# Attention A's opening: where GpSimd subtracts and clears, where the stacked rows lie, and in which order ScalarE rounds and sums

## The diff under test

Four things are changed. GpSimd waits, ahead of the third of its subtractions for the first half of the weights, until VectorE has rounded the second half. GpSimd clears the value buffer `vg` behind the subtractions for `Wv` and `Wo` instead of ahead of them. The 16 partitions that one stacking transfer writes are no longer adjacent: slot s of a group takes partitions s, s+4, s+8, ... of the group's 64, in place of 16s to 16s+15; the two rows of the maxima move to slot 3 in the same way. ScalarE rounds each rotated group ahead of the sum of a feed-forward weight, not behind it.

```diff
--- before.py
+++ after.py
@@ -34,7 +34,7 @@
 HALF = DH // 2
 MROWS = 2
 PIECE = 2
-KROWS = 3 * DH
+SLOTS = 4
 PIECES = H // PIECE
 DIRECT = 3
 RG = P // 2
@@ -290,16 +290,16 @@
 
         def stack_row(eng, g, s, slot, a):
 
-            at = RG * (g % 2) + slot * DH
-            eng.dma_start((qs, ks)[s][at:at + DH, g // 2, :, :].rearrange("p h t -> p (h t)").bitcast(F32),
+            at = RG * (g % 2) + slot
+            eng.dma_start((qs, ks)[s][at:RG * (g % 2 + 1):SLOTS, g // 2, :, :].rearrange("p h t -> p (h t)").bitcast(F32),
                           parts[64 * s:64 * (s + 1), g, a]).then_inc(stack_in[g], 16)
 
         def max_rows(eng, q):
 
             k, g = divmod(PIECE * q, GH)
-            at = RG * (k % 2) + KROWS
+            at = RG * (k % 2) + SLOTS - 1
             eng.wait_ge(p1_red, 3 * PIECE * (q + 1))
-            eng.dma_start(qs[at:at + MROWS, k // 2, g:g + PIECE, :].rearrange("p h t -> p (h t)").bitcast(F32),
+            eng.dma_start(qs[at:at + SLOTS * MROWS:SLOTS, k // 2, g:g + PIECE, :].rearrange("p h t -> p (h t)").bitcast(F32),
                           mT[:, :]).then_inc(m_in[q], 16)
 
         @block.sync
@@ -389,12 +389,10 @@
 
             for i, (kind, y, m) in enumerate(WQK):
                 pool.wait_ge(wq_hi[0], i + 1)
+                if i == 2:
+                    pool.wait_ge(wq_hi[1], 3)
                 pool.tensor_tensor(of_groups(big_lo, 0, kind, y), wqk_of(0, m), of_groups(big_hi, 0, kind, y).bitcast(F32),
                                    ALU.subtract).then_inc(wq_lo[0], 1)
-            pool.memset(vg[:, :, :, :], 0.0).then_inc(vg_pad, 1)
-            pool.wait_ge(vg_pad, 1)
-
-            pool.memset(vg[:, :, :, DH:DH + 1], 1.0).then_inc(vg_pad, 1)
             pool.wait_ge(wa_hi, 1)
             pool.wait_ge(wq_lo[1], 3)
             pool.tensor_tensor(wv_lo[:, :, :].rearrange("p k c -> p (k c)"), wv_raw,
@@ -402,6 +400,10 @@
             pool.wait_ge(wa_hi, 2)
             pool.tensor_tensor(woa_lo[:, :, :].rearrange("p k c -> p (k c)"), woa_raw,
                                woa_hi[:, :, :].rearrange("p k c -> p (k c)").bitcast(F32), ALU.subtract).then_inc(wa_lo, 1)
+            pool.memset(vg[:, :, :, :], 0.0).then_inc(vg_pad, 1)
+            pool.wait_ge(vg_pad, 1)
+
+            pool.memset(vg[:, :, :, DH:DH + 1], 1.0).then_inc(vg_pad, 1)
 
             pool.memset(mrow[:, :, :].bitcast(F32), 0.0).then_inc(mrow_zero, 1)
             pool.wait_ge(ident_in, 16)
@@ -569,10 +571,10 @@
             act.wait_ge(woa_in, 16)
             act.activation(woa_hi[:, :, :].rearrange("p k c -> p (k c)"), woa_raw, ACT.Copy).then_inc(wa_hi, 1)
             for g in range(NG):
+                act.wait_ge(pj_rot, g + 1)
+                act.activation(parts[:, g, 0].bitcast(F32R), rot[:, g % 2, 1], ACT.Copy).then_inc(pj_hi, 1)
                 if g < 3:
                     sum_weights(g)
-                act.wait_ge(pj_rot, g + 1)
-                act.activation(parts[:, g, 0].bitcast(F32R), rot[:, g % 2, 1], ACT.Copy).then_inc(pj_hi, 1)
             act.wait_ge(as_tot, 1)
             act.activation(total[:, :], bank[TR_BANK][:, 0:3], ACT.Copy).then_inc(tot_out, 1)
             act.wait_ge(vg_pad, 2)
```

## The program it belongs to

```python
# x: (4, 512, 256)
x = x + attn_a(layernorm(x)); x = x + ffn(layernorm(x))
x = x + attn_b(layernorm(x)); x = x + ffn(layernorm(x))

def attn_a(x):
    q = concat([heads(x @ Wq_sem.T), rope(heads(x @ Wq_geo.T))])
    k = concat([heads(x @ Wk_sem.T), rope(heads(x @ Wk_geo.T))])
    v = heads(x @ Wv.T)
    scores = where(causal, q @ k.T / sqrt(16), min)
    return merge(softmax(scores) @ v) @ Wo.T

def quantize(w):                  # of w1, w2, w3 in ffn
    gamma = mean(abs(w))
    return clip(round(w / (gamma + 1e-8)), -1, 1)
```

## Where the time went without the edit

| | |
|---|---|
| median of 3 runs | 271.74 us (271.29 to 272.64) |
| profiled execution, its own time | 273.18 us |
| spans of its eight cores | 267.2, 271.0, 269.4, 269.1, 270.4, 267.6, 269.6, 269.4 us |
| mean granted TensorE clock of each core | 0.995, 0.983, 0.983, 0.982, 0.983, 1.000, 0.983, 0.983 |
| TensorE, matmuls | busy 249.3 us, 92% of the slowest core's span |
| VectorE / ScalarE / GpSimd | busy 70% / 60% / 53% |
| DMA | 16.82 MB, mean 62 GB/s |

### One profiled run, no edit

The page is one execution under the profiler, slowest core; times in us unless marked ns, Lnnn a source line. Parts: engine busy times, 40 slices in busy tenths (PEclk is TensorE's granted clock), DMA queues, the critical chain, the costliest instruction groups (busy, mean ns, idle before and its releaser), DMA issues.

```text
span 271.0 us, 4996 instructions; the slowest of 8 cores (267.2 to 271.0 us)
## 1 busy us (share of the span) xinstructions
PE 249.3 (92%) x1720; PEld 211.6 (78%) x1720; DVE 190.4 (70%) x485; ACT 161.8 (60%) x331; POOL 142.7 (53%) x143
## 2 busy tenths in 40 slices
PE   7589999999988798798899999999999999998894
PEld 6468868766556587588799998999989999996593
DVE  6579498889936675726684988769697787843643
ACT  7267207776738246017785869476775858772341
POOL 8651497100001880543867869885997857343200
PEclk9979999999999999979999999999999999999998
DMA  6977999200071054000000403005040000000001
GB/s 153 273 258 104 116 115 118 26 5 2 4 247 62 4 174 135 1 2 0 0 2 1 174 2 97 39 2 174 2 137 2 0 1 2 0 2 0 0 4 39
DMA packets 7714, 16.82 MB, mean 62 GB/s; under 512 B 1274, under 2 KB 3786, under 8 KB 7690
## 3 DMA queue, kind: packets, MB, share of 16 engines
q1 hardware_dynamic: 7672, 16.50, 25.8%
q10 hardware_dynamic: 18, 0.01, 0.0%
HBM read 13.06 MB, written 0.26 MB: 49 GB/s over the span
## 4 chain that ended last, share of the span: by engine, by line
PE 68%; DVE 14%; POOL 6%; issue 5%; DMA 3%; ACT 2%; SPq 1%; POOLq 0%; DVEq 0%; ACTq 0%
PE psum L1181 15%; PE psum L1566 7%; PE psum L1412 6%; PE psum L1212 5%; PE psum L1592 4%; PE psum L1269 4%; PE psum L1321 4%; PE psum L1192 3%; DMA U<-in_wqk 3%; PE psum L1424 3%; PE psum L1549 2%; PE psum L1295 2%; PE psum L1550 2%; PE psum L1520 2%; POOL kvinv L491 2%
## 5 line engine op out<-in xcount | busy, mean ns | idle before, releaser
L690 ACT ACTIVATE relu<-psum,bias,scale 128x256 f32<-128x256 f32 x64 | 32.0, 570 | 7.7 <-DVE scale L1064 3.5
L875 DVE CUSTOM_DVE_ANT_0 xn<-psum,maskrow 128x512 f32<-128x512 f32 (+1 forms) x64 | 27.6, 487 | 6.0 <-PE psum L1269 5.2
L1566 PE MATMUL psum<-attn,vsb 128*128 128x256 f32 x128 | 30.5, 380 | 0.8 <-DVE attn L1005 0.8
L451 POOL TENSOR_TENSOR w_lo<-w_raw,w_hi 128x512 fp32r<-128x512 f32 (+1 forms) x24 | 27.5, 1160 | 1.5 <-DVE xn L810 0.8
L612 ACT ACTIVATE U<-psum 128x512 f32<-128x512 f32 (+1 forms) x48 | 22.8, 524 | 9.0 <-PE psum L1308 6.9
L384 POOL TENSOR_TENSOR varied<-mv,eps 128x2 f32<-128x2 f32 (+1 forms) x8 | 1.8, 222 | 48.6 <-DVE mv L801 48.5
L1566 PEld LDWEIGHTS psum<-attn,vsb 128*128 128x128 f32 x128 | 23.0, 190 | 3.6 <-DVE attn L1005 1.2
L502 POOL TENSOR_TENSOR g_lo<-gated,g_hi 128x256 fp32r<-128x256 f32 x16 | 12.3, 768 | 21.8 <-ACT g_hi L745 14.6
L1005 DVE TENSOR_TENSOR attn<-relu 128x512 f32<-128x512 f32 x24 | 18.3, 762 | 3.7 <-ACT relu L690 3.7
L1295 PE MATMUL psum<-qs,ks 64*128 64x512 f32 (+1 forms) x64 | 20.8, 372 | 0.0
L1192 PE MATMUL psum<-woa_hi 128*128 128x512 f32 x79 | 20.7, 402 | 0.0
(11 more groups left out here) (219 smaller groups left out, 783.2 us busy)
## 6 DMA issues: line engine op xcount, KB each, us to landing
w_raw<-in_wb SPq DMA_DIRECT2D x8, 896.0 KB, 4.7
ffn_raw<-in_w SPq DMA_DIRECT2D x3, 768.0 KB, 11.7
qs<-parts SPq DMA_DIRECT2D x12, 128.0 KB, 8.0
ks<-parts SPq DMA_DIRECT2D x12, 128.0 KB, 8.8
qw_raw<-in_wq SPq DMA_DIRECT2D x4, 256.0 KB, 4.8
U<-in_wqk SPq DMA_DIRECT2D x2, 384.0 KB, 7.6
xres<-in_x SPq DMA_DIRECT2D x2, 256.0 KB, 3.4
U<-in_consts SPq DMA_DIRECT2D x2, 128.0 KB, 7.1
```

The lines of the kernel that those rows point to most:

```text
L451: pool.tensor_tensor(w_lo[p % 2][:, at], w_raw[p % 2][:, at], w_hi[p % 2][:, at].bitcast(F32), ALU.subtract).then_inc(w_lo_set, 1)
L690: act.activation(relu[hh][:, j, :], bank[SIM_BANKS[j // 2]][:, (j % 2) * OWN:(j % 2 + 1) * OWN], ACT.Relu, bias=bias[p % 2][:, j, hh:hh + ...
L875: last = dve.tensor_tensor_reduce(masked[:, (3 * n + j) % 2, c:c + w], bank[to][:, c:c + w], maskrow[:, S - w:S], 1.0, -3.0e38, ALU.add, A ...
L1566: last = pe.matmul(bank[AGG_BANKS[hh]][:, 0:OWN], vsb[p % 2][:, j, hh, :], attn[hh][:, j, :], start=(j == 0), stop=(j == TB - 1))
```

## Measured

New time over old: 0.9897, so faster.

The changed kernel takes 269.66 us (median of nine runs, 268.86 to 271.40) against 271.74 us before (271.23 to 273.22); the ratio is 0.9897, 95% interval 0.9870 to 0.9923 (the two medians alone give 0.9923, its upper end). Now and then an execution, of the kernel before too, has cores of a die at a lower clock and takes some per cent longer, and the ratios leave such executions out. The profiled execution took 270.77 us; its cores' spans are 268.9, 266.8, 267.6, 267.2, 268.2, 266.4, 264.5 and 265.8 us.

What follows compares the result with a forecast made beforehand. The prediction took TensorE to wait on VectorE's casts at the start of Attention A; 1.9 us from the casts and about 1.3 us from the clock gave 271.7 - 3.2 = 268.5 us, range 266.3 to 270.7.

Steps and rivals of the forecast that it cites:

- The casts' share: Start of Attention A: VectorE's three casts, freed from GpSimd, end near 12.3 rather than 14.23 us, 1.9 us on the path.
- The clock's share: Projections: with under 1.5 us of TensorE idleness every core keeps its clock, 0.30 of 4.5 us, about 1.3 us more.
- First scores at 29 to 29.5, 3 us earlier: Start of the score matmuls: put at 29 to 29.5 us, against 30.58 on core 5 and 32.26 on core 1.
- later stages shift with it: Stages behind the first scores: they hang on each other and shift with the 3 us advance.
- Spreading should land the rows no later than now: Stacking transfers ahead of the scores: spread destination rows land no later than now, with their issue 3 us earlier too.
- The way to slower that was named: Stacking: spread row transfers a third slower, group 0 lands after 33 us, about 273.5 us total; slower given 0.04.
- The ScalarE reorder keeps a sum from standing ahead of a rotated group.: Ahead of the first scores: ScalarE's new order keeps a sum of 1.5 us from standing ahead of a rotated group.

## Review

### Why the prediction was right, and where its steps missed

The forecast was 268.5 us, 3.2 us less, in a range of 266.3 to 270.7. Measured were 269.66 us by the median, 2.1 us less; the ratio 0.9897 is worth 2.8 us of 271.74, 2.1 to 3.5 by its interval. The forecast took 3.2 us from two terms, 1.9 us from VectorE's casts (its roundings of the second half of the weights) and 1.3 us from TensorE's clock. The first scores did come 3.2 us earlier, but by 2.6 and 0.6 us: one term was too small and the other too large, and that they make the same sum is luck.

**The main cause: GpSimd no longer holds up VectorE's casts.** Three casts took 3.35 us (mean of eight cores) and take 0.95, and the first projection matmul, which waits for them, starts 2.6 us earlier. With only GpSimd's part of the change undone the kernel stood at 0.9977 of before (0.9937 to 1.0017), so the gain needs it; with GpSimd's part and the spread rows, and ScalarE in its old order, it stood at 0.9885, so these two are enough. The collision can be seen in the old kernel's trace, core 1, instruction by instruction:

```profile
10.80 0.67 DVE L832 CAST big_hi<-U 128x256 fp32r<-128x256 f32 x1 [2.50 <-DMA U<-in_wqk]
...
11.28 0.77 POOL L392 TENSOR_TENSOR big_lo<-U,big_hi 128x256 fp32r<-128x256 f32 x1
11.39 2.55 DVE L832 CAST big_hi<-U 128x256 fp32r<-128x256 f32 x1
11.99 1.80 POOL L394 MEMSET vg<- 128x2048 f32 x1
```

The second cast starts 0.11 us behind the start of GpSimd's third subtraction and ends at 13.94 us, 0.15 us behind the end of the memset. So it was held through two GpSimd instructions, on all eight cores alike (2.55 to 2.57 us). By this reading GpSimd's new wait clears away the subtraction and the later place clears away the memset; they were not tried singly. The first cast still meets a subtraction after the change, and took 0.41 to 0.87 us there against 0.28 us for the two behind it. The Trainium skill, "SBUF — State Buffer", section "Who interferes with whom", says that a cast in a two-port mode and GpSimd exclude each other for a whole instruction; the trace agrees in that the cast ended only behind the GpSimd instructions, and shows it passed over at the change from one of them to the next. Whether the cast ran in such a mode no run here shows.

**The casts' share, put at 1.9 us**, was too small: they got 2.4 us shorter on average, and with a start 0.2 us earlier the projections began 2.6 us earlier (13.6 to 11.1 us).

**The clock's share, put at 1.3 us,** came only in part. The half level, which six of eight cores had for some 3.5 us between 13 and 20 us, is gone: ahead of the projections TensorE now stands still for 1.48 us at most, where it stood 2.17 to 3.40. On the two cores whose clock was full throughout this stretch after the change, first projection to first scores took 16.5 us, against 17.8 us on the six cores that had fallen: 1.3 us, as forecast. But in this execution all four cores of one die had 0.81 from about 21 to 35 us, and two of the other die for some 5 us (neither of the clock's two levels of 1.2 and 2.4 GHz, which are 0.50 and 1.00). So the mean of the stretch shrank by 0.6 us only (17.6 to 17.0); two cores of before had no fall to lose, but waits of 0.67 and 0.83 us for rows that are gone now. The Trainium skill, "TensorE: Matmul & The Clock Gate", section "Seeing it yourself", tells of a peak-current limiter that takes a die to 13/16 of the clock when three of its cores run dense matmuls. The first die's 0.81 agrees with it; the second die, where two cores stayed at 1.00, doesn't show a whole die. What sets the spell off here stays open: it was absent with six fewer fill matmuls ahead of the projections, and also with only ScalarE's order put back, each seen in one profiled execution.

**"First scores at 29 to 29.5, 3 us earlier; later stages shift with it."** The first scores came 3.2 us earlier on average (31.25 to 28.04; 27.3 to 29.2 over the cores, as the forecast had gone by the latest core). But the rest of the kernel took 0.9 us longer (237.96 to 238.88), which the forecast had at nothing. The clock is where it sits, as far as two profiled executions can tell. The cores with a mean clock of 1.000 took 237.0 us from there before and 237.2 after, so the later stages by themselves did shift. What was added is the end of the 0.81 spell, on four cores, and more drops to 0.50 between 110 and 131 us: six over the eight cores before, nine after. With six fewer fill matmuls the same change had no 0.81 and four such drops, and took 237.8 us. In nine runs of the changed kernel the six core spans at a mean clock of 1.000 average 264.9 us, the five at 0.972 268.7 us. The slowest of eight cores sets the time, so it is one with a poor clock.

**"Spreading should land the rows no later than now"** understated the step on which the change stands. The rows of `qs` land in 3.0 us instead of 8.0 (medians of the slowest core). Without the spreading, GpSimd's part alone made the kernel 5.1% slower (1.0508, 1.0384 to 1.0632), and adjacent rows with all the rest took 276.6 us or more. I had priced the wait for rows at its own length, 0.83 us on one core, and not at what a longer one does: after 2.70 us of it the clock was 0.50 for over 40 us and the core ended at 288.4 us, where a core that had waited 1.20 us and kept its clock ended at 266.3 us. With the rows adjacent, all the rest of the change, and 20 fill matmuls instead of eight ahead of the first scores, no core went above 276.0 us: three cores still stood still for 1.54 to 4.89 us ahead of the fill matmuls and fell to 0.50, but were back before the scores began. So a standstill can bring the fall, and what TensorE runs behind it has a part in how long it lasts. The way to slower that was named, spread rows a third slower, has the sign wrong; the kernel with spread rows alone had no gain, but no wait for rows either. The Trainium skill, "SBUF — State Buffer", section "Door 1: The DMA port swizzle", gives about 104 GB/s for a transfer over partitions 0 to 15 and 196 over 0 to 63, because four and eight ports are reached. In 27.4 to 32 us the core's DMA moved 114 GB/s with adjacent rows and 211 with spread ones, so this case agrees; which ports the transfers used no run here shows.

**"The ScalarE reorder keeps a sum from standing ahead of a rotated group."** True, and worth nothing that shows: with the old order put back the ratio was 0.9885 (0.9848 to 0.9922), from five of its eight runs. The other three took 282.6 to 284.7 us; the kernel before had 286.5 and 286.8 us in two of nine runs on that chip, so whether the order has a part in them stays open.

### What to carry to other kernels

Look for a long instruction among short ones of the same shape on VectorE, and at what GpSimd runs until it ends: here it was enough to move GpSimd's work by a few microseconds. When a stage is brought forward, find the next thing it will wait for and make that early first: an advance that ends in a standstill of TensorE can cost many times its length through the clock. Undo a change part by part: two parts, one worthless and one harmful alone, made this gain together. A transfer that writes few partitions is worth trying with these partitions spaced apart, if the consumer doesn't mind the order.

### What the runs showed of the hardware that was not expected

- A 128x256 cast takes 275 to 282 ns with GpSimd standing still (changed kernel, eight cores), and 2.55 to 2.57 us across a GpSimd subtraction and memset.
- 128 KB written to 16 partitions lands in 7.6 to 9.6 us when they are adjacent and in 2.4 to 3.6 us when they are four apart (medians by core, kernel before and changed kernel), behind transfers of their own kind.
- The length of a standstill alone doesn't tell whether the clock falls. In the kernel before, 2.17 us ahead of the projections was followed by 0.50, and 2.46 and 2.67 us were not. With the GpSimd part alone, 2.58 and 2.70 us ahead of the scores were followed by 0.50 and six waits of 0.39 to 1.50 us were not; with ScalarE's old order put back two cores fell for some 4 and 7 us behind waits of 0.6 and 1.06 us in all among the scores.
- Nor does a busy TensorE alone bring the clock back soon. Where it fell into the score stage it stayed at 0.50 for over 40 us on the worst core, with TensorE busy throughout (72 matmuls in 20 us against 174 on a core at 1.00); where 20 fill matmuls followed, it was back within them.
